# A depthwise convolution as 3 steps of 4 column strips, ScalarE's seed at the head of a slot, and semaphores counted per PSUM bank

### What does this kernel compute?

```python
x = _layernorm(src, ln1_g, ln1_b) @ w_in + b_in          # 512 channels
x = jax.lax.conv_general_dilated(x, conv_w, window_strides=(1, 1), padding='SAME',
                                 feature_group_count=Dn, ...) + conv_b   # 3x3, depthwise
x = jax.nn.gelu(x).reshape(B, L, Dn)                      # L = 3136
dt_raw, Bm, Cm = jnp.split(x @ w_x, [R, R + N], axis=-1)  # R = 16, N = 64
dt = jax.nn.softplus(dt_raw @ w_dt + dt_bias)
def step(h, inp):
    xt, dtt, Bt, Ct = inp
    h = jnp.exp(dtt[:, :, None] * A) * h + (dtt * xt)[:, :, None] * Bt[:, None, :]
    return (h, jnp.einsum('bdn,bn->bd', h, Ct))
```

### What was edited?

Convolution: `x_halo` holds three image rows of 32 channels under one another (96 partitions, the last 32 zero) for each of 4 channel groups. One matmul per horizontal tap and group sums all three vertical taps into a strip of 32 output partitions. `CC = 32`, `CG = 4`; a step issues four such matmuls, and steps stand at slots 0, 4 and 8 of 16 instead of 0 to 8. The stored diagonals shrink from 9x128 to 3x4x32 columns. Seed: issued before both decays of a slot. Semaphores: `wB_ready` and `scanned` count the two banks of a slot singly.

```diff
-                sp.dma_start(x_halo[:, :, :, :].rearrange("p k b w -> p k (b w)"),
-                             XI[t, :, bass.ds(n, CK), :]).then_inc(halo_loaded, 16)
+                for k in reversed(range(CK)):
+                    sp.dma_start(x_halo[CC * k:CC * k + CC, :, :, :].rearrange("c g b w -> c g (b w)"),
+                                 XI[t, :, bass.ds(n + k, 1), :].rearrange("(g c) r n -> c g (r n)", c=CC)
+                                 ).then_inc(halo_loaded, 16)
...
# VectorE, scan
-                dve.wait_ge(wB_ready, K + 1)
+                dve.wait_ge(wB_ready, 2 * K + 2)
                 for i in range(HP):
-                    last = nc.vector.tensor_tensor_scan(
+                    nc.vector.tensor_tensor_scan(
...
-                        wB_ps[:, j % 2, i, 0:GD * SL], 0.0, ALU.mult, ALU.add)
-                last.then_inc(scanned, 1)
+                        wB_ps[:, j % 2, i, 0:GD * SL], 0.0, ALU.mult, ALU.add).then_inc(scanned, 1)
...
# TensorE, outer
-                wait(pe, scanned, K - 1)
                 for i in range(HP):
+                    wait(pe, scanned, 2 * K + i - 3)
...
-                last.then_inc(wB_ready, 1)
+                    last.then_inc(wB_ready, 1)
...
# TensorE, row_steps
-                if t < DT and tap < TAPS:
+                if t < DT and step % 4 == 0 and step < 4 * CK:
...
-                    step = nc.tensor.matmul(row_ps[:, 0:T].rearrange("p (b w) -> p b w", w=W)[:, :, lo:hi],
-                                            conv_diag[:, CK * ky + kx, :],
-                                            x_halo[:, ky, :, lo + kx - 1:hi + kx - 1],
-                                            start=tap == 0, stop=tap == TAPS - 1)
+                    for g in range(CG):
+                        last = nc.tensor.matmul(
+                            row_ps[CC * g:CC * g + CC, 0:T].rearrange("p (b w) -> p b w", w=W)[:, :, lo:hi],
+                            conv_diag[:, kx, g, :], x_halo[:, g, :, lo + kx - 1:hi + kx - 1],
+                            start=step == 0, stop=step == 4 * (CK - 1), skip_group_check=True)
...
# ScalarE, row_of_tokens
-                        if u + 1 < NDG or more:
-                            decay(NDG * y + u + 1, (u + 1) % NDG, FPJ * j, FPJ * j + 1)
                         seed(y, u, j)
                         if u + 1 < NDG or more:
-                            decay(NDG * y + u + 1, (u + 1) % NDG, FPJ * j + 1, FPJ * j + FPJ)
+                            decay(NDG * y + u + 1, (u + 1) % NDG, FPJ * j, FPJ * j + FPJ)
```

More of the change, by code:

```diff
@@ L1027 @@
 TAPS = CK * CK
+CC = 32
+CG = P // CC
 NTT = 4
@@ L1070, in phase_scan @@
         y_sb = [sb(f"y_sb{v}", [P, NST, GD]) for v in range(2)]
-        conv_k = sb("conv_k", [P, DT, TAPS])
-        conv_diag = sb("conv_diag", [P, TAPS, P])
+        conv_k = sb("conv_k", [P, CK, DT * CG])
+        diag_pair = sb("diag_pair", [P, CC])
+        diag_cc = sb("diag_cc", [P, CC])
+        conv_diag = sb("conv_diag", [P, CK, CG, CC])
         conv_bias = sb("conv_bias", [P, DT])
@@ L1077, in phase_scan @@
         dt_bias = sb("dt_bias", [P, DT])
-        x_halo = sb("x_halo", [P, CK, NB, W])
+        x_halo = sb("x_halo", [P, CG, NB, W])
         xg = sb("xg", [P, DT, T])
@@ L1104, in phase_scan @@
         a_ready = sem("a_ready")
+        pad_clear = sem("pad_clear")
+        diag_ready = sem("diag_ready")
         diag_made = sem("diag_made")
@@ L1147, in phase_scan @@
             (dt_bias[:, :], columns(a["L1_conv_dt_bias"], DT)),
-        ] + [(conv_k[:, t, :], a["L1_conv_conv_w"].rearrange("a b o (t p) -> t p (a b o)", p=P)[t])
-             for t in range(DT)] + [
+        ] + [(conv_k[CC * k:CC * k + CC, :, :], a["L1_conv_conv_w"][k].rearrange("x o (t c) -> c x (o t)", c=CC))
+             for k in range(CK)] + [
             (A_log[:, :, half, :], a["L1_conv_A_log"].rearrange("(t p) n -> p t n", p=P)) for half in range(2)]
@@ L1207, in _ @@
                 sp.wait_ge(diag_made, t + 1)
-                sp.dma_start(CD[t], conv_diag[:, :, :].rearrange("p k m -> p (k m)")).then_inc(diag_kept, 16)
+                sp.dma_start(CD[t], conv_diag[:, :, :, :].rearrange("p x g m -> p (x g m)")).then_inc(diag_kept, 16)
             sp.wait_ge(diag_kept, 16 * DT)
@@ L1216, in load_halo @@
                     wait(sp, row_full, full(n - 1, "conv3"))
-                sp.dma_start(x_halo[:, :, :, :].rearrange("p k b w -> p k (b w)"),
-                             XI[t, :, bass.ds(n, CK), :]).then_inc(halo_loaded, 16)
-                sp.dma_start(conv_diag[:, :, :].rearrange("p k m -> p (k m)"), CD[t]).then_inc(halo_loaded, 16)
+                for k in reversed(range(CK)):
+                    sp.dma_start(x_halo[CC * k:CC * k + CC, :, :, :].rearrange("c g b w -> c g (b w)"),
+                                 XI[t, :, bass.ds(n + k, 1), :].rearrange("(g c) r n -> c g (r n)", c=CC)
+                                 ).then_inc(halo_loaded, 16)
+                sp.dma_start(conv_diag[:, :, :, :].rearrange("p x g m -> p (x g m)"), CD[t]).then_inc(halo_loaded, 16)
             def store_xg(n):
@@ L1264, in load_bc @@
                 wait(sp, b_stored, 32 * NSP * NSP * (y + 1))
-                wait(sp, wB_ready, TILES * (y - 1) + 1 if not isinstance(y, int) or y > 0 else 0)
+                wait(sp, seeded, TILES * (y - 1) + 1 if not isinstance(y, int) or y > 0 else 0)
                 for x in range(TAU):
@@ L1303, in row_of_tokens @@
                                 sp.wait_ge(x_stored[j], 32 * TAU * (y + 2))
-                        wait(sp, wB_ready, NJ * unit)
+                        wait(sp, seeded, NJ * unit)
                         load_x(y if u + 1 < NDG else after, (u + 1) % NDG, (u + 1) % 4)
@@ L1390, in keep_carry @@
                 j = NJ - 2 + half
-                pool.wait_ge(scanned, NJ * (NDG * y + u) + j + 1)
+                pool.wait_ge(scanned, 2 * NJ * (NDG * y + u) + 2 * j + 2)
                 nc.gpsimd.tensor_tensor(carry[:, u, half, :, :], hs[:, j % RING, :, :, TS],
@@ L1515, in _ @@
         def _(dve):
+            nc.vector.memset(conv_k[CK * CC:P, :, :], 0.0).then_inc(pad_clear, 1)
+            nc.vector.memset(x_halo[CK * CC:P, :, :, :], 0.0).then_inc(pad_clear, 1)
+            dve.wait_ge(pad_clear, 2)
             dve.wait_ge(s_ready, 1)
+            nc.vector.tensor_tensor(diag_pair[:, :], ident[:, 0:CC], ident[:, CC:2 * CC], ALU.add).then_inc(diag_ready, 1)
+            dve.wait_ge(diag_ready, 1)
+            nc.vector.tensor_tensor(diag_cc[:, :], diag_pair[:, :], ident[:, 2 * CC:3 * CC], ALU.add
+                                    ).then_inc(diag_ready, 1)
+            dve.wait_ge(diag_ready, 2)
             dve.wait_ge(s_const, 16 * NCONST)
@@ L1519, in _ @@
                 wait(dve, diag_kept, 16 * t)
-                for tap in range(TAPS):
-                    last = nc.vector.tensor_scalar(conv_diag[:, tap, :], ident[:, :], conv_k[:, t, tap:tap + 1],
-                                                   None, ALU.mult)
+                for kx in range(CK):
+                    for g in range(CG):
+                        last = nc.vector.tensor_scalar(conv_diag[:, kx, g, :], diag_cc[:, :],
+                                                       conv_k[:, kx, CG * t + g:CG * t + g + 1], None, ALU.mult)
                 last.then_inc(diag_made, 1)
@@ L1588, in _ @@
             pe.wait_ge(a_exp, 1)
-            ORDER = [(1, 1)] + [(y, x) for y in range(CK) for x in range(CK) if (y, x) != (1, 1)]
+            ORDER = [1, 0, 2]
             def outer(y, v, u, j):
@@ L1624, in contract @@
                 q = NST * (NDG * y + u) + st
-                pe.wait_ge(scanned, 2 * q + 2)
+                pe.wait_ge(scanned, 4 * q + 4)
                 wait(pe, fan_taken, q)
@@ L1638, in row_steps @@
             def row_steps(n, s):
-                t, tap = s // CONV, s % CONV
-                if t < DT and tap < TAPS:
-                    if tap == 0:
-                        pe.wait_ge(halo_loaded, 32 * (DT * n + t) + 32)
+                t, step = s // CONV, s % CONV
+                if t < DT and step % 4 == 0 and step < 4 * CK:
+                    if step == 0:
+                        pe.wait_ge(halo_loaded, 16 * (CK + 1) * (DT * n + t) + 16 * (CK + 1))
                         if t > 0:
@@ L1647, in row_steps @@
                             wait(pe, row_dve, by_dve(n - 1, "x_rest3"))
-                    ky, kx = ORDER[tap]
+                    kx = ORDER[step // 4]
                     lo, hi = max(0, 1 - kx), min(W, W + 1 - kx)
-                    step = nc.tensor.matmul(row_ps[:, 0:T].rearrange("p (b w) -> p b w", w=W)[:, :, lo:hi],
-                                            conv_diag[:, CK * ky + kx, :],
-                                            x_halo[:, ky, :, lo + kx - 1:hi + kx - 1],
-                                            start=tap == 0, stop=tap == TAPS - 1)
-                    if tap == TAPS - 1:
-                        step.then_inc(row_full, 1)
```

(13 more changed lines are left out.)

### What did one profiled run look like?

The page is one execution under the profiler, slowest core; times in us unless marked ns, Lnnn a source line. Parts: engine busy times, 40 slices in busy tenths (PEclk is TensorE's granted clock), DMA queues, the critical chain, the costliest instruction groups (busy, mean ns, idle before and its releaser), DMA issues. The chain is left out here.

```text
span 27303.4 us, 548101 instructions
## 1 busy us (share of the span) xinstructions
PE 21728.1 (80%) x140484; PEld 11632.0 (43%) x140484; DVE 20056.7 (73%) x24099; ACT 17230.1 (63%) x48102; POOL 9824.9 (36%) x22607
## 2 busy tenths in 40 slices
PE   8777777775888888888888888888888888887555
PEld 5455555552444444444444444444444444443333
DVE  4566666664888888888888888888888888889222
ACT  3344444344777777777777777777777777777111
POOL 0000000003444444444444444444444444444111
PEclk9888888887999999999999999999999999999777
DMA  4322222222222222222222222222222222221222
GB/s 150 98 74 72 72 74 73 72 69 56 50 51 50 51 53 51 51 53 51 50 53 51 51 53 51 51 51 51 51 52 51 51 51 51 51 51 26 77 75 74
DMA packets 4199800, 1634.23 MB, mean 60 GB/s; under 512 B 3415553, under 2 KB 3942530, under 8 KB 4196499
## 3 DMA queue, kind: packets, MB, share of 16 engines
q1 hardware_dynamic: 4196499, 1596.75, 24.7%
HBM read 1084.70 MB, written 511.12 MB: 58 GB/s over the span
## 5 line engine op out<-in xcount | busy, mean ns | idle before, releaser
L1543 DVE TENSOR_TENSOR_SCAN s_hs<-s_dA,s_wB_ps 128x480 f32<-128x480 f32 x14336 | 15464.4, 1136 | 3131.9 <-ACT s_wB_ps L1730 2701.1
L1740 ACT ACTIVATE s_dA<-s_dt_ps,s_A_sb 128x224 f32<-128x224 f32 x28672 | 11432.0, 463 | 4223.8 <-PE s_dt_ps L1618 2941.1
L1605 PE MATMUL s_wB_ps<-s_x_diag,s_b_rows 126*128 126x224 bf16 x28672 | 6955.3, 400 | 1968.3 <-DVE s_hs L1543 1818.6
L1605 PEld LDWEIGHTS s_wB_ps<-s_x_diag,s_b_rows 126*128 126x128 bf16 x28672 | 3107.3, 122 | 6140.0 <-DVE s_hs L1543 4578.0
L1618 PE MATMUL s_dt_ps<-s_dt_rows,s_pick 72*128 72x448 bf16 x14336 | 4589.4, 385 | 1005.0 <-ACT s_dA L1740 993.9
L1401 POOL TENSOR_TENSOR s_own<-s_fan,s_mask 128x224 f32<-128x224 f32 x3584 | 2257.0, 630 | 8003.7 <-ACT s_fan L1752 7996.0
L1631 PE MATMUL s_fan_ps<-s_hs,s_c_cols 128*32 128x224 f32 x57344 | 3802.0, 382 | 2.6 <-DVE s_hs L1543 2.3
L1618 PEld LDWEIGHTS s_dt_ps<-s_dt_rows,s_pick 72*128 72x128 bf16 x14336 | 1874.7, 131 | 2760.8 <-ACT s_dA L1740 2080.7
L1631 PEld LDWEIGHTS s_fan_ps<-s_hs,s_c_cols 128*32 128x32 f32 x57344 | 1690.7, 111 | 1474.0 <-issue 1045.5
L942 ACT ACTIVATE b_probs<-b_scores,b_neg_max 128x256 f32<-128x256 f32 x1568 | 722.0, 473 | 2053.4 <-DVE b_neg_max L699 2053.4
L1650 PE MATMUL s_row_ps<-s_x_halo,s_conv_diag 128*128 128x440 f32 (+1 forms) x4032 | 1941.0, 566 | 74.4 <-DMA s_conv_diag<-CD 74.4
(11 more groups left out here) (190 smaller groups left out, 21779.0 us busy)
## 6 DMA issues: line engine op xcount, KB each, us to landing
s_x_diag<-XR SPq DMA_DIRECT2D x6272, 36.0 KB
s_x_halo<-XI SPq DMA_DIRECT2D x224, 672.0 KB, 4.4
s_conv_diag<-CD SPq DMA_DIRECT2D x224, 576.0 KB, 5.5
b_k_sel<-KT SPq DMA_DIRECT2D x1568, 64.0 KB, 1.8
b_v_sel<-VN SPq DMA_DIRECT2D x1568, 64.0 KB, 2.2
DTR<-s_dts SPq DMA_DIRECT2D x1344, 56.0 KB, 3.7
XR<-s_xs SPq DMA_DIRECT2D x2352, 32.0 KB, 1.9
s_dt_rows<-DTR SPq DMA_DIRECT2D x896, 84.0 KB
```

The costliest lines, as they stand in the source:

```text
L1543: last = nc.vector.tensor_tensor_scan(hs[:, j % RING, i, :, :].rearrange("p d t -> p (d t)"), dA[u % 2][:, st, HP * half + i, :, :].rearra ...
L1605: last = nc.tensor.matmul(by_time[:, 1 + TAU * g:1 + TAU * g + TAU, :], b_rows[v][:, (NG * st + g) * PAIRS_B + p, :], x_diag[u % 2][:, :, ...
L1740: step = nc.scalar.activation(dA[u % 2][:, :, :, d, 1:SL].rearrange("n s p t -> n p s t"), dt_ps[:, f % 2, i * T // 2:(i + 1) * T // 2].re ...
```

### What were the times without the change?

| | before |
| --- | --- |
| time, median of 3 runs | 27324.57 us (27315.89 to 27339.34) |
| the profiled execution's own time / its span | 27305.21 / 27303.4 us |
| mean granted TensorE clock | 0.926 |
| busy: TensorE, VectorE, ScalarE, GpSimd | 21728.1, 20056.7, 17230.1, 9824.9 us |
| the scans on VectorE (L1543), 14,336 | 15464.4 us busy, 3131.9 us idle before them |
| convolution matmuls (L1650), 4,032 records | 1941.0 us busy |
| seeds (L1730) from hs | 1564.5 us busy, 291 ns each |

### Did it help?

Change in run time: -6.2%.

| | before | after |
| --- | --- | --- |
| time, median | 27,320.23 us (27,293.78 to 27,339.34, 4 runs) | 25,622.58 us (25,616.66 to 25,629.24, 4 runs) |
| span of the profiled execution | 27,303.4 us | 25,622.3 us |
| first scan to end of last scan | 18,696.7 us | 17,048.7 us |

The ratio is 0.9379, 95% interval 0.9363 to 0.9396: 1,698 us less, against the 1,475 us that the prediction took off. Of the 1,681 us between the two spans, 1,648 us lie between the first and the last scan. TensorE's mean granted clock was 0.926 before and 0.922 after, so the clock isn't behind the gain.

A forecast was written before the change was run, and what follows sets the result against it. The prediction took VectorE's 3,131.9 us idle before its scans as the most to win; 670 us from the convolution half and 800 us from the other half, together 1,470 us, took 27,325 to 25,850 us, range 25,250 to 26,550.

The forecast's parts named there:

- the 0.8 us of the decay ahead of it: Scan phase, each slot: ScalarE's seed no longer stands behind a decay that waits for TensorE, losing 0.8 us.
- slots with convolution steps are held by TensorE: Convolution half: TensorE works there without a pause, so VectorE waits 0.71 us per two slots, against 0.20 us elsewhere.
- narrow strips run side by side: Convolution steps on TensorE: strips of 32 columns overlap, so a step of four counts about 1.0 us.
- two thirds of the convolution's TensorE time goes: Convolution on TensorE: nine full-width steps per channel tile become three of four narrow ones, removing two thirds of its time.
- 16 narrow products: TensorE's products before the change, done in 1.02 us; taken as showing that strips of 32 columns overlap.
- The term for the convolution half: Slots with convolution steps and their neighbours: 840 us of VectorE waits, 80% taken back, 670 us.
- The term for the other half: Projections and splits of each row: about 2,290 us of VectorE idle time, 35% hidden by an early seed, 800 us.
- the 3,131.9 us of idle time: VectorE's whole idle time before its scans, claimed as the most the change can win.
- the first product of a slot may start one scan earlier: Scan phase, TensorE's products: each slot's first product may start one scan, 1.07 us, earlier.
- The strongest way to be wrong: Convolution steps: four strips run serially at 0.8 us each, stalling TensorE and eating the gain; about 27,500 us, slower 0.05.

### Why was the prediction right, and where its terms were off?

The scan phase goes through 56 rows of 16 units of 8 slots, two scans to a slot; the first 64 slots of a row are its convolution half, the last 64 its other half. A pair is two neighbouring slots. In a slot TensorE writes products into a pair of PSUM banks and spreads of dt, ScalarE puts the carried state at the head of the products (the seed) and makes decays for the next unit from the spreads, and VectorE scans.

- **The main cause of the outcome.** ScalarE issued the seed of a slot behind a decay, which waits for TensorE's spread. The two pairs of product banks alternate, so two slots lasted one slot's scans (2.15 us) plus the chain from a scan's end to the next scan of the same banks: products, a spread, a decay pair, the seed, 2.34 us, together 4.49 us. The prediction said that the seed would lose the 0.8 us of the decay ahead of it. The early seed took 0.86 us out of that chain (from products to seed 0.97 us in place of 1.83), which brings it to about 1.5 us and under the scans: a pair takes 4.2 us. This edit alone gave 1,138 us (26,144.6 against 27,282.6 us), two thirds of the 1,698 us; made only in the 112 slots of a row that don't begin a unit it gave 845 us, and made only in the 16 that do, 208 us. With the seed moved the other way, behind both decays, the same pair took 5.17 us and the kernel 1,875 us more. ScalarE had the same instructions each time. So in the slots without convolution steps the length of the chain, and not the total work of an engine, set the pace.

- **The convolution: right in kind.** It was forecast that slots with convolution steps are held by TensorE, that narrow strips run side by side, and that two thirds of the convolution's TensorE time goes. All three hold. With the early seed and the old convolution a pair with such steps stayed at about 4.9 us with TensorE without a pause. Four strips took 0.94 us, where one full-width step took 0.90 to 1.00 us. The convolution's matmuls were busy for 1,941.0 us before and 669.6 us after. The Trainium skill, in TensorEngine Tiling (Array Packing), under Theoretical Speedup, gives up to 4x for a dimension of 32 or less; this trace agrees, with 8 records of strips in 0.94 us and 2 full-width ones in 0.90 to 1.00 us. The "16 narrow products" from which the forecast drew this are 16 records, which is 8 fp32 matmuls of two records each; the conclusion stands. The new convolution alone gave 382 us.

- **The two belong together.** The early seed and the new convolution, with the semaphores counted per slot as before, gave 1,766 us (25,516.3 against 27,282.6 us), more than the 1,138 and 382 us that they gave alone. A unit of 8 slots with convolution steps took 20.34 us; the convolution alone took off 1.50 us, the seed alone 0.37 us, both 3.41 us, because each left the other's limit standing. The prediction had no term for that.

- **The term for the convolution half was too small**: 670 us forecast, 80% of the idle time counted there. Measured were 18.9 us per row, times 56 rows 1,058 us. The error was in the inventory more than in the share: it counted 3.9 us of idle time per 16 slots, 15.6 us per row, from waits of 0.71 and 0.20 us. VectorE's idle time there was 27.9 us per row (9.5 after, two thirds less). The 1.06 us at the turn of every unit, where the seed stood behind a decay whose buffer was still being read, wasn't in it at all, nor were the GELU with its two table loads (VectorE waited 3.94 us there) and the turn of the program's loop (about 3 us more in every second row).

- **The term for the other half was too large**: 800 us forecast, 35% of 2,290 us, all the idle time that the count for the convolution half had left over. Measured were 10.5 us per row, 588 us. Between its scans VectorE had 31.3 us per row before and has 22.2 us now, with about 2 us of other work of its own in each: about 30% less, so the guessed share was near, but of some 1,630 us idle and not 2,290. What is left stands mostly around ScalarE's switches to Ln and back, four per row, which hold 14.5 of the 22.2 us (timeline of ScalarE after):

```profile
16244.15 1.28 ACT L1823 ACT_TABLE_LOAD   x1
16245.45 0.58 ACT L1823 ACTIVATE s_lg<-s_ex 128x448 f32<-128x448 f32 x1
16245.93 0.21 ACT L1747 ACTIVATE s_wB_ps<-s_carry 128x64 f32<-128x64 f32 x1
16246.16 1.28 ACT L1757 ACT_TABLE_LOAD   x1
16247.45 1.47 ACT L1757 ACTIVATE s_dA<-s_dt_ps,s_A_sb 128x224 f32<-128x224 f32 x4
```

  Two loads of 1.28 us, and the decays behind them, aren't hidden by an early seed: VectorE waited 1.12, 0.92 and 1.72 us in the ten microseconds that follow. That these loads are the cause of the remaining holes is read from the order of events and was not tested. The two errors, -388 and +212 us, come from one wrong split of the idle time and partly cancelled. That the sum (1,475 us) was nearer to the measured 1,698 us than its parts is in part luck. It was also said that the 3,131.9 us of idle time are the most that can be won; 120 of the 1,648 us that the scan phase lost came from scans that now overlap and weren't in that figure.

- **The semaphores per bank** were named as a help ("the first product of a slot may start one scan earlier"). They gave nothing in the full change: without them it took 25,516.3 us (ratio 0.9356) against 25,622.6 us (0.9379) with them, touching intervals. Alone, with the seed still late, they gave 146 us (ratio 0.9942): they shorten the same chain, and once the seed has shortened it below the scans there is nothing left for them. With them a unit takes 17.1 us in place of 16.9 us; 0.11 us of that stands in its first slot, where the time from its last scan to the next slot's first is 1.16 us in place of 1.05 us. Why isn't settled.

- **The strongest way to be wrong** was that the four strips run one after another, over 3 us per step, and make the kernel slower; a step took 0.94 us.

### What carries over to other kernels?

Where buffers alternate, write down the chain from the release of a buffer to its next use, and compare it with the time that the other buffer's work gives; once the chain is the longer one, work for a later stage that stands in it is paid in full on every round (0.68 us here), though no slice of the profile's page shows an engine 90% busy in the scan phase before, and a second shortening of a chain that is already hidden buys nothing. Removing the longest wait in one place (the 1.06 us at a turn) mostly moves it, unless the slots behind it have slack to take up the delay: 20.3 us per row went at the turns and 15.9 us came back elsewhere. And where two limits lie close together, try the edits together before judging either: here 1,138 and 382 us became 1,766 us.

### What was not expected of the hardware?

- Four strips of 32 output columns in fp32 run in the time of one full-width step, but the change of width isn't free. From the start of the spread ahead of a step to the start of the products behind it TensorE took 1.16 us with a full-width step (16,064.06 to 16,065.22, seed alone moved) and 1.39 us with four strips (16,044.97 to 16,046.36, after), 0.23 us more. The weight loads show a pause at each change between full width and 32 columns, and none is listed where a full-width step follows a full-width spread (the strips after, then two full-width steps before, the first behind the narrow products with C, the second behind a spread):

```profile
16045.48 0.16 PEld L1667 LDWEIGHTS s_row_ps<-s_x_halo,s_conv_diag 128*32 128x32 f32 x8 [0.37 <-issue]
```

```profile
16025.92 0.30 PEld L1650 LDWEIGHTS s_row_ps<-s_x_halo,s_conv_diag 128*128 128x128 f32 x2 [0.38 <-issue]
...
16027.71 0.38 PEld L1650 LDWEIGHTS s_row_ps<-s_x_halo,s_conv_diag 128*128 128x128 f32 x2
```

- The busy time of a group can fall without any gain for its engine. The decays' fell from 11,432.0 to 10,605.8 us with the same 28,672 instructions, since four in a row are counted as 1.45 us and two runs of two as 0.79 us each. But a seed and four decays took ScalarE 1.66 us from the first start to the last end in both orders (16,003.10 to 16,004.76 before, 15,451.13 to 15,452.79 with the seed moved): each starts about 0.1 us before the one ahead has ended, whichever it is.
